# Recurrence front taken by halves, and key loads of the last attention held behind the maxima's parts

## The chip, the cores and the metric

The kernel runs on one core of one Trainium2 chip. The metric is device time in microseconds (us) from start to end of one launch; lower is better. Before the change three runs took 472.57, 471.54 and 463.07 us, the median is 471.54 us. All durations below come from one profiled execution that took 467.2 us, of which the span from first to last instruction is 465.5 us.

## What is computed

Six pre-norm residual blocks on x (8 batches, 100 tokens, 256 features), with a context of 8 x 361 x 256: block 0 is attention over the batch axis with a position term, block 1 cross attention, block 2 a mixture of eight experts with capacity, block 3 a gated recurrence, block 4 cross attention with 16 heads of 16, block 5 a ternary linear layer. The two blocks that matter here, cut:

```
# block 3
a_proj, i_proj, v = split(layernorm(x) @ W_aiv, 3)       # each 1024 wide
a = sigmoid(a_proj + decay_bias); i = sigmoid(i_proj)
u = sqrt(max(1 - a*a, 1e-8)) * (i * v)
h[t] = a[t]*h[t-1] + u[t]                                # written in chunks of 64 with floors
x = x + h @ W_mix + b_mix
# block 4
q, k, v = projections of layernorm(x), ctx, ctx          # 16 heads
x = x + softmax(where(mask, q k^T / 4, -inf)) v @ Wo^T + bo
```

## The kernel before

The program is written by hand, one instruction stream for each engine, with semaphores between them. Each engine works strictly in the order of its stream; SP, ACT and POOL also start DMAs, and such a start takes the engine's place in its stream like any instruction.

**Block 3.** The 1024 channels lie in 8 groups j of 128. For each j three products are made by TensorE (`aiv`, L1299): w=0 gives a, w=1 gives i, w=2 gives v, each in two halves g of four batches (400 columns), one bank for each half. `AIV` sets the order (0,0), (1,0), (0,1), (0,2), (2,0), (1,1), (1,2), (3,0) and on. The halves g=0 of the first three products run before the second half of the normalised x is transposed (L1046) and copied out by ScalarE (`xt_out`, L811). ScalarE then takes sigmoids (`gate`, L929 and L931), squares (L938) and, for two groups together, roots (L942); sigmoid and root stand in different function tables, so each change of kind costs an ACT_TABLE_LOAD. VectorE does, for each j, `decay` (clamp L1710, one column L1713, scan L1716), `gated` (L1724, L1727) and `inputs` (L1700, scan L1703). GpSimd (POOL) makes rstd (`rsqrt`, L639) and sets the pad columns (L744 to L749) that gates and scans need.

**Between the blocks.** `mix` (L1327) multiplies the states with W_mix. The queries of block 4 are made for pairs p of batches: `x_tr` (L1347), `x_out` (L967), `q_mm` (L1357), `q_out` (L981, L985), a split in three bf16 parts (for p=0 on VectorE, else `split_query` on POOL, L760 to L763), stores to DRAM (L557) and loads in another layout (`load_queries`, L431), all of these by SP except part 0 of p=0 and p=1, which ACT loads. ACT waits for the store of that part before it goes on.

**Block 4.** Keys of batch b stand in slot b % 4: `key_ones` (L443) fills three constant rows of a slot once, `load_keys` (L449 six times, L452 once, 1.09 MB) brings parts and mask. Slot 1 is loaded by ACT, slots 0, 2 and 3 by SP, batches 4 to 7 by POOL. Ahead of the first product of the block TensorE waits for `ks_one` of all four slots:

```python
            pe.wait_ge(qs_one[0], 16)
            pe.wait_ge(ks_one, 16 * KSLOTS)
```

From there on a table `PLAN` lays the work on ticks, 16 for each batch b: `maxima` (L1402, row maximum of the scores, eight units on the even ticks from 16b), row maxima by VectorE (L1797), split of the maxima in parts on POOL (L781 to L784), `parts` (L1415, their transpose, tick 16b+21), a copy by ACT (L1012), `load_maxima` (L438, three small DMAs on SP into the rows of the queries, semaphore `nm_ld`), `scores` (L1433, from tick 16b+28; its first unit waits for `nm_ld`), exponentials (L1005), `weighted` (L1448), `sums_tr` (L1462) and the output projection (L1057). The first unit of `maxima(b)` waits for the keys of b. TensorE has nothing it may take ahead of these waits.

Of the kernel before, what the change touches and what calls it, by code (L numbers as in the profile page):

```python
# [32 lines left out]
ALU = mybir.AluOpType  # L33
# [12 lines left out]
G = 2  # L46
GB = B // G
# [29 lines left out]
def build(nc, a, out):  # L77
    ctx = ExitStack()
    with ctx:
# [254 lines left out]
        q4_first = sem("q4_first")  # L334
        uu_used = sem("uu_used")
        q4_out = sem("q4_out")
        q4_split = sem("q4_split")
# [150 lines left out]
        def _(sp):  # L488
# [100 lines left out]
            load_keys(sp, 0)  # L589
            sp.wait_ge(state, RT)  # L590
            key_ones(sp, 2)
            load_keys(sp, 2)
            query_ones(0, 1)
            queries_through(0)
            key_ones(sp, 3)
            load_keys(sp, 3)
            queries_through(1)
            for b in range(B):
# [18 lines left out]
        def _(pool):  # L617
# [17 lines left out]
                    allow_small_or_imprecise_dtypes=True).then_inc(consts, 1)  # L635
            def rsqrt(L):
                for g in range(G):
                    pool.wait_ge(var_ready, G * ln(L) + g + 1)
                    gp.tensor_tensor(rstd[:, GB * g:GB * g + GB], ve[:, GB * g:GB * g + GB], mhalf[:],  # L639
                                     ALU.pow).then_inc(rstd_ready, 1)  # L640
# [93 lines left out]
            for b in range(B):  # L734
# [3 lines left out]
                ).then_inc(gat[b], 16)  # L738
            rsqrt(3)

# [7 lines left out]
            gp.memset(BT[0][:, :, 0:1], 1.0 / FLOOR)  # L748
            gp.memset(BT[1][:, :, 0:1], 1.0 / FLOOR).then_inc(pads, 1)  # L749
            bias(3)  # L750

# [23 lines left out]
            for b in range(B):  # L775

                i = b % 2
                pool.wait_ge(mx_out, PAIRS * (b + 1))
                if b >= 2:
                    pool.wait_ge(np_tr, b - 1)  # L780
                link(gp.tensor_copy(NP[:, i, 0], NM[:, i]))  # L781
                link(gp.tensor_tensor(NM[:, i], NM[:, i], NP[:, i, 0], ALU.subtract))
                link(gp.tensor_copy(NP[:, i, 1], NM[:, i]))
                gp.tensor_tensor(NP[:, i, 2], NM[:, i], NP[:, i, 1], ALU.subtract).then_inc(np_ready, 1)  # L784
                if b == 0:
                    split_query(2)
                    bias_pair(0)
                    bias_pair(1)
                    rsqrt_pair(3)
                elif b == 1:  # L790
                    split_query(3)
                    bias_pair(2)
                    bias_pair(3)
                if b >= 2 and b + 2 < B:

                    pool.wait_ge(st_mm, HG * NJ * (b - 1))
                    load_keys(pool, b + 2)
            rsqrt(5)
# [3 lines left out]
        def _(act):  # L802
# [115 lines left out]
            side("gather")  # L918
            xt_out(xn_tr, 3 * G, xt_ready)
            act.wait_ge(pads, 1)  # L920

            def gate(j, w):
                dst = (DEC, UU)[w]
                act.wait_ge(aiv_mm, AT[j, w] + 1)
                for g in range(G):
                    src = PS[2 * aiv_pair(j, w) + g][:, 0:GC].rearrange("p (b t) -> p b t", b=GB)
                    o = dst[:, j, GB * g:GB * g + GB, 1:TP]
                    if w == 0:
                        ins = sc.activation(o, src, ACT.Sigmoid, bias=CB[:, C_DEC + j:C_DEC + j + 1])  # L929
                    else:  # L930
                        ins = sc.activation(o, src, ACT.Sigmoid)  # L931
                ins.then_inc(sig, 1)

# [9 lines left out]

            gate(0, 0)
            for j in range(RT):
                if j + 1 < RT:
                    gate(j + 1, 0)
                gate(j, 1)
                if j == 0:
                    square(0)  # L950
                if j + 1 < RT:
                    square(j + 1)
                if j % 2 == 0:
                    root(j)
                    root(j + 1)
# [78 lines left out]
        def _(pe):  # L1034
# [271 lines left out]
            pe.wait_ge(xt_ready, 3 * KT * G + KT)  # L1306
            for i in range(3):
                aiv(i, 0)
            transposes(3 * B, 1)
# [181 lines left out]
        def _(dve):  # L1491
# [205 lines left out]
            def inputs(j):  # L1697
# [6 lines left out]
                                     ).then_inc(state, 1)  # L1704

            def decay(j):
                a_t = DEC[:, j, :, 1:TP]
                bt = BT[j % 2]
                dve.wait_ge(sig, SIG_AT[j, 0])
                v.tensor_scalar(a_t, a_t, FLOOR, 1.0, ALU.max, ALU.min).then_inc(clamped, 1)  # L1710
                dve.wait_ge(clamped, j + 1)

                v.tensor_scalar(bt[:, :, 1 + CHUNK:2 + CHUNK], DEC[:, j, :, 1 + CHUNK:2 + CHUNK],  # L1713
                                1.0 / FLOOR, None, ALU.mult).then_inc(reset64, 1)
                dve.wait_ge(reset64, j + 1)
                v.tensor_tensor_scan(flat(CD[j % 2]), flat(DEC[:, j]), flat(bt), 0.0, ALU.mult, ALU.max  # L1716
                                     ).then_inc(cdec, 1)

# [10 lines left out]

            dve.wait_ge(pads, 1)  # L1730
            decay(0)
            for j in range(RT):
# [127 lines left out]
```

## Time and profile before

| | before |
|---|---|
| median of three runs | 471.54 us |
| runs | 463.07, 471.54, 472.57 us |
| profiled execution, its span | 467.2 us, 465.5 us |
| mean granted TensorE clock | 0.941 |
| PE busy (share of span) | 408.8 us (88%) |
| DVE busy | 261.9 us (56%) |
| ACT busy | 171.1 us (37%) |
| POOL busy | 134.8 us (29%) |

PE is TensorE, PEld its weight loads, DVE VectorE, ACT ScalarE, POOL GpSimd; SPq, ACTq and POOLq are DMA starts on those queues. A timeline row gives start, duration, engine, line, operation, output and input, the number of instructions and, in brackets, how long the engine was idle before it and who ended the idle time. A landing time runs from the start of a DMA to the last of its data. Stretches of a timeline overlap a little at their ends, since matmul ends are modelled.

### The profile page before, as it was taken

Reading aid. Unit: us, or ns where it says so; the run is one execution under the profiler, and the core shown is the slowest. Engines: PE = TensorE matmul, PEld = TensorE weight load, DVE = VectorE, ACT = ScalarE, POOL = GpSimd, SP = SyncE. Lnnn points to the kernel's source line nnn. Section 1 sums busy time; section 2 is a strip of 40 time slices with the busy share of each in tenths; the row PEclk is TensorE's granted clock in tenths of the full one; section 3 lists DMA queues with packets and bytes.
Section 4 is the critical chain, followed back from the end, with each engine's and each line's share of the span. In section 5 each row is a group of like instructions: output and inputs, shape, how many; then the busy total and the mean of one; then the engine's idle time right before and its main releaser. Section 6 shows DMA issues by size and latency. Waiting matters only on the chain.

```text
span 465.5 us, 7422 instructions
## 1 busy us (share of the span) xinstructions
PE 408.8 (88%) x2936; PEld 272.9 (59%) x2936; DVE 261.9 (56%) x483; ACT 171.1 (37%) x349; POOL 134.8 (29%) x185
## 2 busy tenths in 40 slices
PE   1999976976999998399889999988989898999976
PEld 1556643634566875287645555566756665666655
DVE  5048558798024553011736999973685475677323
ACT  0450530000453224132329466601144564556740
POOL 4720039232754104801660000000251651230100
PEclk9999999997999997779989999999985897999999
DMA  8993003000111598412200000097721073430002
GB/s 238 382 250 97 1 1 96 0 0 1 48 48 49 175 357 359 125 55 74 64 1 0 2 0 0 1 197 162 171 62 51 8 201 70 99 100 2 4 2 70
DMA packets 32829, 42.17 MB, mean 91 GB/s; under 512 B 7692, under 2 KB 29112, under 8 KB 32398
## 3 DMA queue, kind: packets, MB, share of 16 engines
q1 hardware_dynamic: 29877, 34.18, 25.1%
q0 software_dynamic: 2304, 5.76, 4.8%
q10 hardware_dynamic: 614, 1.77, 1.8%
q8 instruction: 23, 0.38, 0.4%
q14 instruction: 11, 0.09, 0.1%
HBM read 33.00 MB, written 8.98 MB: 90 GB/s over the span
## 4 chain that ended last, share of the span: by engine, by line
PE 52%; DVE 18%; DMA 8%; POOL 8%; issue 6%; ACT 6%; SPq 1%; ACTq 0%; DVEq 0%; POOLq 0%
PE banks L1057 5%; PE banks L1448 5%; PE banks L1112 4%; PE banks L1433 4%; PE banks L1402 3%; PE banks L1086 3%; DMA RC<-NT 3%; DVE RA L481 3%; PE banks L1046 2%; PE banks L1327 2%; PE banks L1137 2%; PE banks L1218 2%; PE banks L1236 2%; PE banks L1279 2%; DVE RC L1612 2%
## 5 line engine op out<-in xcount | busy, mean ns | idle before, releaser
L1797 DVE TENSOR_REDUCE NM<-banks 100x2 f32<-100x722 f32 x64 | 56.7, 904 | 30.5 <-PE banks L1402 30.0
L1299 PE MATMUL banks<-XT,RBG 128*128 128x400 f32 x192 | 66.7, 510 | 2.1 <-ACT XT L811 2.1
L1299 PEld LDWEIGHTS banks<-XT,RBG 128*128 128x128 f32 x192 | 37.1, 194 | 30.8 <-issue 3.1
L1005 ACT ACTIVATE CT<-banks 128x400 f32<-128x400 f32 (+1 forms) x72 | 35.8, 504 | 32.9 <-PE banks L1433 31.5
L811 ACT ACTIVATE XT<-banks 128x800 f32<-128x800 f32 x12 | 10.0, 838 | 77.2 <-PE banks L1046 77.1
L1327 PE MATMUL banks<-W,RC 128*100 128x256 f32 x128 | 30.7, 379 | 1.2 <-DVE RC L1703 1.2
L1046 PE MATMUL banks<-identf,XN 100*128 100x100 f32 x96 | 14.7, 309 | 17.9 <-DVE XN L1515 10.0
L754 POOL TENSOR_TENSOR rstd<-ve,mhalf 100x2 f32<-100x2 f32 x4 | 2.8, 703 | 89.2 <-DVE ve L1765 89.2
L1086 PE MATMUL banks<-CT,W 128*128 128x361 f32 x64 | 24.5, 536 | 1.9 <-ACT SELT L833 1.9
L1448 PE MATMUL banks<-CT,RV 128*17 128x100 f32 (+1 forms) x576 | 26.2, 274 | 0.0
L1185 PE MATMUL banks<-RC,SELT 128*128 128x400 f32 x64 | 23.7, 516 | 2.7 <-DVE RC L1598 2.4
L1558 DVE TENSOR_TENSOR RC<-RV 128x800 f32<-128x800 f32 x16 | 15.3, 999 | 18.1 <-ACT RV L853 15.7
L639 POOL TENSOR_TENSOR rstd<-ve,mhalf 100x4 f32<-100x4 f32 x10 | 10.6, 1063 | 50.3 <-DVE ve L1510 50.3
L1327 PEld LDWEIGHTS banks<-W,RC 128*100 128x100 f32 x128 | 21.0, 167 | 6.8 <-DVE RC L1703 1.6
L1046 PEld LDWEIGHTS banks<-identf,XN 100*128 100x128 f32 x96 | 12.2, 173 | 21.1 <-issue 10.3
L677 POOL TENSOR_TENSOR RA<-RA 128x722 f32<-128x722 f32 x6 | 9.1, 1510 | 52.3 <-ACT RA L833 52.3
L1501 DVE BATCH_NORM_STATS2 st<-X 100x6 f32<-100x256 f32 x48 | 19.5, 423 | 6.6 <-DMA X<-in_x 5.5
L1097 PE MATMUL banks<-W,CT 128*128 128x256 f32 (+1 forms) x96 | 21.8, 385 | 0.5 <-DVE RC L1686 0.5
L1686 DVE TENSOR_TENSOR RC<-banks,RC 100x256 f32<-100x256 f32 x8 | 3.4, 426 | 32.7 <-PE banks L1288 32.7
L1097 PEld LDWEIGHTS banks<-W,CT 128*128 128x128 f32 (+1 forms) x96 | 17.9, 188 | 4.5 <-DVE RC L1686 0.9
L1057 PE MATMUL banks<-W,RA 128*100 128x256 f32 x32 | 10.3, 453 | 11.5 <-DVE X L1540 7.0
L1185 PEld LDWEIGHTS banks<-RC,SELT 128*128 128x128 f32 x64 | 12.4, 197 | 12.5 <-DVE RC L1598 3.0
(241 smaller groups left out, 846.2 us busy)
## 6 DMA issues: line engine op xcount, KB each, us to landing
RA<-in_L_ffn_W SPq DMA_DIRECT2D x2, 2048.0 KB, 12.2
k_parts<-RA SPq DMA_DIRECT2D x18, 180.5 KB, 3.7
RBG<-in_L_attn_W_aiv SPq DMA_DIRECT2D x1, 3072.0 KB, 16.2
CT<-in_ctx_t SPq DMA_DIRECT2D x2, 1444.0 KB, 11.4
RA<-k_parts SPq DMA_DIRECT2D x12, 180.5 KB, 6.3
RBG<-k_parts POOLq DMA_DIRECT2D x12, 180.5 KB, 4.1
RA<-k_parts POOLq DMA_DIRECT2D x12, 180.5 KB, 3.9
RBG<-in_ctx SPq DMA_DIRECT2D x2, 1024.0 KB, 17.7
```

The costliest lines, as they stand in the source:

```text
L1005: sc.activation(P4[slot][0:n, g * HG * T:(g + 1) * HG * T], PS[4 + w % 2][0:n, 0:HG * T], ACT.Exp).then_inc(st_exp, 1)
L1046: ins = nc.tensor.transpose(PS[2 * g + k][:, j * T:j * T + T], XN[:, b, k * P:(k + 1) * P], identf[0:T, 0:T])
L1057: ins = mm(bank[0:T, 0:D], lhs(k), rhs(k), start=(k == 0), stop=(k == KT - 1))
L1086: ins = mm((lo, hi)[m][:, 0:S], W4[:, 0, k, m * P:(m + 1) * P], CT[:, k, b * S:(b + 1) * S], start=(k == 0), stop=(k == KT - 1))
L1097: ins = mm(o, CT[:, k, b * S + s0:b * S + s0 + n], W4[:, 1, k, :], start=(k == 0), stop=(k == KT - 1))
L1112: ins = mm(PS[4 + i % 2][:, 0:GC], W0[:, w, k, m * P:(m + 1) * P], XT[:, k, GC * g:GC * g + GC], start=(k == 0), stop=(k == KT - 1))
L1185: ins = mm(PS[2 * (u % 3) + g][:, 0:GC], SELT[:, u], AL[:, GB * g:GB * g + GB].rearrange("p s t -> p (s t)"), start=True, stop=True)
L1299: ins = mm(PS[2 * aiv_pair(j, w) + g][:, 0:GC], WA[:, k, c:c + P], XT[:, k, GC * g:GC * g + GC], start=(k == 0), stop=(k == KT - 1))
L1327: ins = mm(PS[MIX_BANK[p]][0:T, b % 2 * D:b % 2 * D + D], UU[:, j, b, 1:TP], WMIX[:, j, :], start=(j == 0 and b % 2 == 0), stop=(j == RT - ...
L1448: ins = mm(PS[6][32 * c:32 * c + VW, g * T:g * T + T], V4[0:n, NJ * b + j, h, :], P4[(NJ * b + j) % PSLOTS][0:n, h * T:h * T + T], start=( ...
L1501: v.bn_stats(st6[:, b], X[:, b]).then_inc(stats_done, 1)
L1797: v.tensor_reduce(NM[:, b % 2, 2 * i:2 * i + 2], PP[w % 2][0:T, :, 0:S], AX.X, ALU.max, negate=True).then_inc(mx_out, 1)
```

## The change

Three things are changed. (1) In block 3 the sigmoid and the clamp and scan of a are done by halves g for j=0 and j=1: TensorE signals `aiv_half` after the g=0 halves of the first two products, ScalarE does those two half gates between the two copies of x, VectorE scans them by four batches. A one-column sigmoid ahead of the first copy sets the table, and POOL does the pads between its two rstd steps. (2) On SP the first two query pairs come ahead of slots 2 and 3. (3) On POOL the key loads of batches 4 to 7 wait for `nm_ld` of the batch two before, and the split of the last query pair and the bias of the last two pairs come after the loads of batch 4.

```diff
@@ SP
             sp.wait_ge(state, RT)
+            query_ones(0, 1)
+            queries_through(0)
             key_ones(sp, 2)
             load_keys(sp, 2)
-            query_ones(0, 1)
-            queries_through(0)
+            queries_through(1)
             key_ones(sp, 3)
             load_keys(sp, 3)
-            queries_through(1)
@@ POOL
-            rsqrt(3)
+            rsqrt(3, 0)
...
             gp.memset(BT[1][:, :, 0:1], 1.0 / FLOOR).then_inc(pads, 1)
+            rsqrt(3, 1)
             bias(3)
...
-                elif b == 1:
+                if b >= 2 and b + 2 < B:
+
+                    pool.wait_ge(st_mm, HG * NJ * (b - 1))
+                    pool.wait_ge(nm_ld[b % 2], 16 * 3 * (b // 2 + 1))
+                    load_keys(pool, b + 2)
+                if b == 2:
                     split_query(3)
                     bias_pair(2)
                     bias_pair(3)
-                if b >= 2 and b + 2 < B:
-
-                    pool.wait_ge(st_mm, HG * NJ * (b - 1))
-                    load_keys(pool, b + 2)
@@ ACT
-            xt_out(xn_tr, 3 * G, xt_ready)
+            sc.activation(BQ16[:, 0:1], BQ16[:, 0:1], ACT.Sigmoid)
+            xt_out(xn_tr, 3 * G, xt_ready, [0])
             act.wait_ge(pads, 1)
...
-            gate(0, 0)
+            for j in range(2):
+                gate(j, 0, [0])
+            xt_out(xn_tr, 3 * G, xt_ready, [1])
+            for j in range(2):
+                gate(j, 0, [1])
             for j in range(RT):
-                if j + 1 < RT:
+                if 1 < j + 1 < RT:
                     gate(j + 1, 0)
@@ PE
-            for i in range(3):
-                aiv(i, 0)
+            for n in range(3):
+                ins = aiv(n, 0)
+                if n < 2:
+                    ins.then_inc(aiv_half, 1)
@@ DVE
+            for j in range(2):
+                dve.wait_ge(sig_half, j + 1)
+                reset_scan(j, 0)
             decay(0)
```

`reset_scan(j, g)` is the old body of `decay` (clamp, one column, scan) on four batches, or on all eight for j from 2 on.

**SP, from the end of block 3 to the first maxima's parts, before** (RA and RC hold queries and keys, `ones_d` the constant, `k_parts` and `q_parts` the stored parts, NT the maxima's parts):

```order
L443 DMA RA<-ones_d 3x5776 [waits state]
L449 DMA RA<-k_parts 16x2x2888 x6
L452 DMA RA<-mask_d 1x16x361
L564 DMA RA<-ones_d 1x3200
L557 DMA q_parts<-WX 128x2x200 [waits q4_first]
...
L443 DMA RA<-ones_d 3x5776
L449 DMA RA<-k_parts 16x2x2888 x6
L452 DMA RA<-mask_d 1x16x361
L557 DMA q_parts<-WX 128x2x200 [waits q4_first]
L557 DMA q_parts<-WX 128x2x200 [waits q4_split1] x2
L564 DMA RC<-ones_d 1x3200 [waits uu_used]
```

The second `L443 DMA RA<-ones_d 3x5776`, the ones of slot 3, stands ahead of the stores of query pair 1. After the change the same stretch reads:

```order
L559 DMA q_parts<-WX 128x2x200 [waits q4_first]
L559 DMA q_parts<-WX 128x2x200 [waits q4_split1] x2
L566 DMA RC<-ones_d 1x3200 [waits uu_used]
L433 DMA RC<-q_parts 16x2x1600 [waits q_st1]
L433 DMA RC<-q_parts 16x2x1600
L433 DMA RC<-q_parts 16x2x1600 [waits q_st2]
L445 DMA RA<-ones_d 3x5776
L451 DMA RA<-k_parts 16x2x2888 x6
L454 DMA RA<-mask_d 1x16x361
L440 DMA RA<-NT 1x16x100 [waits np_out]
```

The ones of slot 3 have moved behind the whole of query pair 1, with its waits for `q4_split1`, `uu_used`, `q_st1` and `q_st2`.

**TensorE, at the first maxima, after the change** (L1341 is `mix`, L1416 is `maxima`):

```order
L1341 MATMUL banks<-W,RC 100x256
L1341 MATMUL banks<-W,RC 100x256 [waits state] x4
L1416 MATMUL banks<-RBG,RA 100x361 [waits ks_ld0,qs_ld0,ks_one,q4_out,qs_one0,consts]
L1416 MATMUL banks<-RBG,RA 100x361
L1341 MATMUL banks<-W,RC 100x256 [waits state]
```

Order and waits here are those of before; the four `mix` above the wait are the ones that signal `uu_used`.

**POOL, after the parts of batch 2's maxima, after the change** (RBG is slot 0, CT and WX are query pair 3, X the residual):

```order
L787 TENSOR_TENSOR NP<-NM,NP 100x16 [waits pool_link]
L451 DMA RBG<-k_parts 16x2x2888 [waits nm_ld0,st_mm]
L451 DMA RBG<-k_parts 16x2x2888 x5
L454 DMA RBG<-mask_d 1x16x361
L763 TENSOR_TENSOR CT<-CT,WX 128x400 [waits q4_out]
L764 CAST WX<-CT 128x400 [waits pool_link]
L766 TENSOR_TENSOR WX<-CT,WX 128x400 [waits q4_split1]
L774 TENSOR_TENSOR X<-X,RB 100x512 [waits xn_ready] x2
L784 CAST NP<-NM 100x16 [waits np_tr,mx_out]
```

Before, the first load had `[waits st_mm]` alone, and the split and the bias stood ahead of batch 2's parts.

## Rows read from the trace of the kernel before

**Rows 1.** The page, chain that ended last, by engine.

```profile
PE 52%; DVE 18%; DMA 8%; POOL 8%; issue 6%; ACT 6%; SPq 1%; ACTq 0%; DVEq 0%; POOLq 0%
```

**Rows 2.** Timeline of DVE in block 3: start us, us, engine, line.

```profile
254.80 0.58 DVE L1710 TENSOR_SCALAR RA<-RA 128x800 f32<-128x800 f32 x1 [2.54 <-ACT RA L929]
...
303.94 0.96 DVE L1724 TENSOR_TENSOR RC<-RC,banks 128x800 f32<-128x800 f32 x1
...
307.01 1.84 DVE L1703 TENSOR_TENSOR_SCAN RC<-RA,RC 128x808 f32<-128x808 f32 x1
```

**Rows 3.** Timeline of ACT, block 3 and the query hand-over.

```profile
242.65 1.28 ACT L929 ACT_TABLE_LOAD   x1 [1.75 <-PE banks L1299]
...
245.86 0.92 ACT L931 ACTIVATE RC<-banks 128x400 f32<-128x400 f32 x2
...
248.29 0.88 ACT L938 ACTIVATE CT<-RA 128x808 f32<-128x808 f32 x1 [0.75 <-DVE RA L1710]
...
322.74 1.87 ACTq L431 DMA_DIRECT2D RA<-q_parts  x3
```

**Rows 4.** Timeline of PE, block 3 to the first maxima.

```profile
240.95 60.72 PE L1299 MATMUL banks<-XT,RBG 128*128 128x400 f32 x180 [0.99 <-ACT XT L811]
...
325.21 1.62 PE L1357 MATMUL banks<-XT,W 128*128 128x200 f32 x8 [1.46 <-ACT XT L967]
...
330.99 0.47 PE L1402 MATMUL banks<-RBG,RA 97*100 97x361 bf16 x2
```

**Rows 5.** Timeline of SP's queue, slots 2 and 3 and query pair 1.

```profile
309.18 4.13 SPq L449 DMA_DIRECT2D RA<-k_parts  x6
...
324.93 0.46 SPq L443 DMA_DIRECT2D RA<-ones_d  x1
...
336.67 2.08 SPq L431 DMA_DIRECT2D RC<-q_parts  x3
```

**Rows 6.** Chain that ended last, in order of time: start us, us, what.

```profile
342.99 0.57 SPq L438
...
344.24 1.75 DMA RA<-NT
...
371.36 0.50 SPq L438
```

**Rows 7.** Timeline of POOL in block 4.

```profile
367.26 2.51 POOL L771 TENSOR_TENSOR X<-X,RB 100x512 f32<-100x512 f32 x2
...
408.31 3.00 POOL L449 DMA_DIRECT2D RA<-k_parts  x6
411.30 0.50 POOL L452 DMA_DIRECT2D RA<-mask_d  x1
```

**Rows 8.** Timeline of PE in block 4.

```profile
370.82 0.23 PE L1415 MATMUL banks<-identb,NP 100*48 100x100 bf16 x1 [1.21 <-POOL NP L784]
...
390.28 0.35 PE L1433 MATMUL banks<-RC,RA 100*128 100x100 bf16 x4 [1.60 <-DMA RC<-NT]
...
398.92 0.23 PE L1415 MATMUL banks<-identb,NP 100*48 100x100 bf16 x1
...
404.53 0.34 PE L1433 MATMUL banks<-RC,RBG 100*128 100x100 bf16 x4
...
406.59 0.51 PE L1402 MATMUL banks<-RA,RC 97*100 97x361 bf16 x2
...
410.43 0.23 PE L1415 MATMUL banks<-identb,NP 100*48 100x100 bf16 x1
```

**Rows 9.** DMA starts from 408 to 412 us, time to landing last.

```profile
RA<-mask_d POOLq DMA_DIRECT2D x1, 11.3 KB, 4.5
```

**Rows 10.** Waits from 300 us on: total us, times, longest.

```profile
PE banks L1433 <- DMA RC<-NT: 2.3, 3, 1.6
```

**Rows 11.** Windows: us, busy of PE, PEld, DVE, ACT, POOL, then PEclk, DMA share, GB/s.

```profile
76.00:80.00 4.00, 0.01 (x1) 0.00 (x0) 3.63 (x4) 0.00 (x0) 3.84 (x4) 1.00 0.15 39
80.00:84.00 4.00, 3.49 (x7) 2.23 (x8) 0.00 (x0) 0.00 (x0) 2.37 (x4) 0.57 0.00 0
392.00:394.00 2.00, 2.00 (x17) 1.05 (x16) 0.91 (x1) 1.00 (x2) 0.31 (x2) 0.50 0.00 0
```

More of the change, by code:

```diff
@@ L335, in build @@
         uu_used = sem("uu_used")
+        aiv_half = sem("aiv_half")
+        sig_half = sem("sig_half")
         q4_out = sem("q4_out")
@@ L635, in _, with rsqrt @@
                     allow_small_or_imprecise_dtypes=True).then_inc(consts, 1)
-            def rsqrt(L):
-                for g in range(G):
+            def rsqrt(L, *groups):
+                for g in groups or range(G):
                     pool.wait_ge(var_ready, G * ln(L) + g + 1)
@@ L918, in _, with gate @@
             side("gather")
-            xt_out(xn_tr, 3 * G, xt_ready)
+            sc.activation(BQ16[:, 0:1], BQ16[:, 0:1], ACT.Sigmoid)
+            xt_out(xn_tr, 3 * G, xt_ready, [0])
             act.wait_ge(pads, 1)
-            def gate(j, w):
+            def gate(j, w, groups=range(G)):
                 dst = (DEC, UU)[w]
-                act.wait_ge(aiv_mm, AT[j, w] + 1)
-                for g in range(G):
+                if groups == [0]:
+                    act.wait_ge(aiv_half, AT[j, w] + 1)
+                else:
+                    act.wait_ge(aiv_mm, AT[j, w] + 1)
+                for g in groups:
                     src = PS[2 * aiv_pair(j, w) + g][:, 0:GC].rearrange("p (b t) -> p b t", b=GB)
@@ L931, in gate @@
                         ins = sc.activation(o, src, ACT.Sigmoid)
-                ins.then_inc(sig, 1)
+                ins.then_inc(sig_half if groups == [0] else sig, 1)
             def square(j):
@@ L1704, in inputs, with reset_scan @@
                                      ).then_inc(state, 1)
+            def reset_scan(j, g):
+                b0, n = (0, B) if g is None else (GB * g, GB)
+                a = DEC[:, j, b0:b0 + n]
+                bt = BT[j % 2][:, b0:b0 + n]
+                ins = v.tensor_scalar(a[:, :, 1:TP], a[:, :, 1:TP], FLOOR, 1.0, ALU.max, ALU.min)
+                if g == 0:
+                    link(ins)
+                else:
+                    ins.then_inc(clamped, 1)
+                    dve.wait_ge(clamped, j + 1)
+                ins = v.tensor_scalar(bt[:, :, 1 + CHUNK:2 + CHUNK], a[:, :, 1 + CHUNK:2 + CHUNK],
+                                      1.0 / FLOOR, None, ALU.mult)
+                if g == 0:
+                    link(ins)
+                else:
+                    ins.then_inc(reset64, 1)
+                    dve.wait_ge(reset64, j + 1)
+                ins = v.tensor_tensor_scan(flat(CD[j % 2][:, b0:b0 + n]), flat(a), flat(bt), 0.0, ALU.mult, ALU.max)
+                if g == 0:
+                    link(ins)
+                else:
+                    ins.then_inc(cdec, 1)
             def decay(j):
-                a_t = DEC[:, j, :, 1:TP]
-                bt = BT[j % 2]
                 dve.wait_ge(sig, SIG_AT[j, 0])
[L1710 to L1717, printed above, removed]
+                reset_scan(j, 1 if j < 2 else None)
             def gated(j):
```

## The prediction

> **What bounds the kernel now.** I read the chain that ended last first: over half of it is TensorE [rows 1], so what counts is when TensorE is made to wait. Then, for the stretches that the change touches, the timelines by engine. In block 3 VectorE is the bound: from the clamp of group 2 at 254.80 to the last scan, which ends at 308.85, it has no idle time, and the one wait inside the block is the 2.54 us ahead of that clamp, for ScalarE's gate [rows 2]. TensorE's products run without a gap from 240.95 to 301.67 (60.72 us for 45 half products, 1.35 us each) [rows 4], so VectorE, whose last multiply starts at 303.94, can come forward by 2.3 us at most before the last product binds. In block 4 TensorE is the bound. The reader should see that it waits there for little: three times for the maxima's parts, 2.3 us together [rows 10], and 1.21 us for POOL [rows 8]. What is not waited for now, but nearly, is the keys: that is where the change works.
>
> **Part 1, halves of a: -1.2 us.** VectorE gets the first halves of two clamps and scans done while it now idles, but its next wait is for ScalarE's gate of group 2, so that chain decides. Now the table load at 242.65 costs 1.28 us and the gate of i starts at 245.86; after the change that gate can start when the third product's second half is there, 240.95 + 3 x 1.35 = 245.0, plus 0.3 until ScalarE sees it (my allowance): 0.56 us sooner. The 0.75 us that the second square waits for VectorE's clamp goes too [rows 3]. Sum 1.3, less 0.1 for handover: 1.2 us, all of it inside the 2.3 us of room above. Bounds: 0 if the gate of group 2 is bound otherwise, 2.3 if the whole room is used. The extra small instructions lie in VectorE's idle time before 245 us; the early sigmoid and the pads lie in idle time of their engines ahead of the same products. Without that cover the table load would cost its 1.28 us [rows 3] as before.
>
> **Part 2, SP's order: +7.3 us, with part 1 and the next saving inside.** Slot 2's loads (started at 309.18, 4.13 us) ran while SP had nothing else. Taken out from ahead of the first queries, they leave the stores alone on the engines; ACT, which holds `x_out(1)` behind loads started at 322.74 [rows 3], gets there sooner, and TensorE's 1.46 us wait for it [rows 4] goes. So TensorE reaches the wait in front of the first maxima 2.7 us earlier, at 330.99 - 2.7 = 328.3. But that wait wants the ones of slot 3. They were started at 324.93, and now come behind the loads of query pair 1, which were started at 336.67 and took 2.08 us, to 338.75 [rows 5]. Those hang on the same chain (mix, normalisation, POOL's split, store), so they shift by 2.7 as well: 336.05. Start 0.46 us, landing 1.75 us as the small DMA of [rows 6]: 338.3. The first maxima start 338.3 - 331.0 = 7.3 us later than before. Below: if the stores, no longer mixed with slot 3's keys, land a microsecond sooner, +6.3. Above: a landing of 4.5 us as in [rows 9], +10.0. Queued behind the wait are all maxima, the rest of mix, and through them VectorE, ACT and the output; TensorE has no other work, so nothing hides it. The wait cannot be met by luck: SP stands at `uu_used`, which the last four mix before the wait signal, and has a load with two landings in it still to do.
>
> After 10 us of idling the clock will be down. After the empty stretch 76 to 80 it was granted at 0.57 for the next 4 us [rows 11], that is mostly 1.2 GHz instead of 2.4, which loses at most half of 3.5 us: +1.7 (0 to 3.3, twice as long).
>
> **Part 3a, POOL's split and bias moved: -1.2 us.** Now they end at 369.77 [rows 7] and hold up the parts of batch 2, for which TensorE waits 1.21 us [rows 8]. After the move SP's queries of pair 3 come later and sit ahead of batch 3's maxima, but they end before these are ready, by part 3b.
>
> **Part 3b, keys behind the maxima's parts: +11.3 us.** The keys of b+2 may start when the parts of b have landed. From the transpose (370.82, [rows 8]) to SP's first start (371.36) are 0.54 us, from the first start at 342.99 to the landing of the third at 345.99 are 3.0 us [rows 6]: 3.5. Then POOL starts six loads and the mask (408.31 to 411.30), and the mask lands 4.5 us after its start [rows 7, 9]: 7.5. Together 11.1 us after the transpose of b the keys are there. TensorE reaches the first maxima of b+2 after 406.59 - 398.92 = 7.7 us of work [rows 8]. So it stalls 3.4 us, at b+2 = 4, 5, 6 and 7, and as each stall shifts the next transpose too, it is paid four times: 13.6 us. Against that stand the 2.3 us of waits for parts, which end [rows 10]. Bounds: with a key landing of 8.2 us, half a microsecond more than here, +13; if keys land 1.5 us sooner with the engines to themselves, +5.3.
>
> The Trainium skill, page "DMA: Bandwidth & Descriptors", section "Anatomy of one DMA", fits a POOL transfer as about 2 us and its bytes by 436 GB/s. For 1.09 MB that would be 4.5 us in place of 7.5, and the stalls would shrink to 0.4 us each (an estimate from the page). The trace does not agree: seven starts and the last landing took 7.5 us.
>
> **Part 3c, the clock: +2.7 us.** A wait of 1.60 us (before 390.28) is followed by 0.50 of the clock [rows 8, 11]. What it costs: from the first scores to the next transpose took 398.92 - 390.28 = 8.64 us there and 410.43 - 404.53 = 5.90 us at full clock, 2.7 us more. Four stalls of 3.4 us could bring four such stretches (10.9 us) or none; I take half, 5.5, less the one that is there now: +2.7 (-2.7 to +8.2).
>
> **Sum.** 7.3 + 1.7 - 1.2 + 11.3 + 2.7 = +21.8 us on the execution of 467.2 us: 489.0 us. That execution is 4.3 us below the median of the runs shown, 471.54; I keep the sum as it is, since the executions differ by 9 us among themselves. About 2% (9.4 us) is what a measurement of this kernel can tell from no change.
>
> **Rivals.**
> Keys in time: the loads, no longer mixed with the small DMAs and stores, finish within the 7.7 us; this happens if landing after POOL's first start takes 4.2 us or less. Then part 3b is -2.3 and 3c -2.7, and the sum is 7.3 + 1.7 - 1.2 - 5.0 = +2.8: 470 us, which is not slower. For it: nothing else would then be on the engines, and the first key starts wait for nobody. Against it: 7.5 us measured. The Trainium skill's fit on the page "DMA: Bandwidth & Descriptors" points to this case (4.5 us, nearly within the limit). Chance 0.13.
> Ones in time: the stall of part 2 does not arise. Then the savings of 2.7 us stand alone, and 3a to 3c add 12.8: +10.1, 477 us. Against it stands the order of SP's queue. Chance 0.07.
> Clock: every stall is followed by a half-speed stretch, and the restart in part 2 by a long one. Part 3c is +8.2 and the restart 3.3: +28.9, 496 us. For it: 1.6 us of waiting was enough once. Chance 0.22.
> As forecast, 480 to 494 us: 0.5. Something that gives back more than the stalls take, such as half-speed stretches that vanish together with keys in time: 0.05, some 460 us. The rest, 0.03, is above.
>
> **Chances.** Faster by over 2%: 0.05. Within 2%: the keys in time, and half of the ones in time, 0.17. Slower: 0.78. The range 474 to 503 leaves out the keys in time and the odd ends.
>
> **What would show it.** In the profile after: the clamp of group 2 near 253.6 us and the last scan's end near 307.7; no idle time of TensorE before `q_mm(1)`; then an idle stretch of about 10 us before the first maxima, ended by the ones of slot 3 or by nothing named, and a clock near half for the first microseconds behind it; no wait of TensorE for NT; four waits of some 3.4 us at the first maxima of batches 4 to 7 for the mask or the key parts; each of these batches 3.4 us longer than batch 6, which loads no keys. I am wrong if TensorE goes from the last mix straight into the maxima, if the key loads land within 5 us of POOL's first start, or if these batches take no longer than batch 6.

## Result: 5.5% slower, and the profile after

| | before | after |
|---|---|---|
| median | 469.83 us (10 runs, 460.63 to 478.76) | 497.43 us (10 runs, 485.4 to 501.39) |
| ratio | | 1.0547 (95%: 1.0462 to 1.0633) |
| profiled execution, its span | 467.2 us, 465.5 us | 492.8 us, 490.7 us |
| mean granted TensorE clock | 0.941 | 0.903 |
| PE busy | 408.8 us (88%) | 420.1 us (86%) |

Medians take in all runs; a ratio compares only the fast runs of each kernel (those within 1.5% of its fastest), so that the two can differ, for small effects even in sign.

The chain that ended last, on the page of the changed kernel:

```profile
PE 66%; DVE 9%; POOL 8%; DMA 7%; issue 6%; ACT 3%; SPq 1%; POOLq 0%; DVEq 0%; ACTq 0%
```

TensorE's share of the chain went from 52% [rows 1] to 66%. Its busy time rose by 11.3 us though it computes the same, at a lower mean clock: I put that part down to the clock and the rest to waiting. Timeline of PE after (columns as in [rows 4]); L1311 is the block 3 product, L1341 `mix`, L1371 `q_mm`, L1416 `maxima`, L1429 `parts`, L1476 `sums_tr`, here that of batch 7:

```profile
235.58 5.88 PE L1311 MATMUL banks<-XT,RBG 128*128 128x400 f32 x12 [1.08 <-ACT XT L815]
243.13 60.72 PE L1311 MATMUL banks<-XT,RBG 128*128 128x400 f32 x180 [0.99 <-ACT XT L815]
...
324.33 1.52 PE L1371 MATMUL banks<-XT,W 128*128 128x200 f32 x8
325.69 4.48 PE L1341 MATMUL banks<-W,RC 128*100 128x256 f32 x20
340.50 0.81 PE L1416 MATMUL banks<-RBG,RA 97*100 97x361 bf16 x2 [10.34 <-issue]
...
381.06 0.22 PE L1429 MATMUL banks<-identb,NP 100*48 100x100 bf16 x1
...
392.44 0.84 PE L1416 MATMUL banks<-RBG,RC 97*100 97x361 bf16 x2 [3.63 <-DMA RBG<-mask_d]
...
398.89 0.28 PE L1429 MATMUL banks<-identb,NP 100*48 100x100 bf16 x1
...
410.78 0.51 PE L1416 MATMUL banks<-RBG,RC 97*100 97x361 bf16 x2 [1.17 <-DMA RBG<-mask_d]
...
414.35 0.23 PE L1429 MATMUL banks<-identb,NP 100*48 100x100 bf16 x1
...
425.29 0.51 PE L1416 MATMUL banks<-RA,RC 97*100 97x361 bf16 x2 [3.20 <-DMA RA<-mask_d]
...
430.61 0.28 PE L1429 MATMUL banks<-identb,NP 100*48 100x100 bf16 x1
...
442.38 0.51 PE L1416 MATMUL banks<-RA,RC 97*100 97x361 bf16 x2
...
471.83 0.92 PE L1476 MATMUL banks<-PICK,WQK 128*100 128x68 f32 x8 [0.62 <-ACT WQK L1030]
```

`q_mm(1)` at 324.33 waits for nothing (1.46 us in [rows 4]); the first maxima stand idle for 10.34 us; the first maxima of batches 4, 5 and 6 wait 3.63, 1.17 and 3.20 us for the mask, the last DMA of their keys, and batch 7 (442.38) not at all. The queue of SP says what the 10.34 us are:

```profile
328.51 5.47 SPq L559 DMA_DIRECT2D q_parts<-WX  x3
334.03 0.32 SPq L566 DMA_DIRECT2D RC<-ones_d  x1
335.43 1.85 SPq L433 DMA_DIRECT2D RC<-q_parts  x3
337.32 0.46 SPq L445 DMA_DIRECT2D RA<-ones_d  x1
```

The ones of slot 3 start at 337.32, 12.4 us later than in [rows 5], and TensorE starts 3.2 us behind that. POOL's queue gives the time of the keys:

```profile
385.12 3.14 POOL L451 DMA_DIRECT2D RBG<-k_parts  x6 [6.23 <-DMA RC<-NT]
388.21 0.54 POOL L454 DMA_DIRECT2D RBG<-mask_d  x1
...
403.68 2.99 POOL L451 DMA_DIRECT2D RBG<-k_parts  x6 [8.93 <-PE banks L1447]
...
418.31 3.12 POOL L451 DMA_DIRECT2D RA<-k_parts  x6 [7.06 <-DMA RC<-NT]
...
434.67 2.98 POOL L451 DMA_DIRECT2D RA<-k_parts  x6 [10.94 <-DMA RC<-NT]
```

385.12 is 4.1 us behind the transpose at 381.06, and the maxima start 7.3 us behind 385.12: 11.4 us in all. The second row names TensorE's scores as what ended the wait; but the scores of batch 1, which the older wait is for, had ended by 386.7, where those of batch 2 begin, so that here too the wait is the new one. Windows of the clock after (columns as in [rows 11]):

```profile
338.00:340.00 2.00, 0.00 (x0) 0.00 (x0) 0.00 (x0) 0.00 (x0) 0.00 (x0) 0.50 0.69 189
...
342.00:344.00 2.00, 2.00 (x7) 1.45 (x6) 1.17 (x2) 0.00 (x0) 0.00 (x0) 0.50 0.78 196
344.00:346.00 2.00, 2.00 (x10) 1.52 (x10) 1.64 (x2) 0.00 (x0) 0.00 (x0) 0.84 0.04 9
...
394.00:396.00 2.00, 2.00 (x16) 1.76 (x15) 0.95 (x4) 0.65 (x2) 0.60 (x3) 0.50 0.62 195
...
404.00:406.00 2.00, 2.00 (x14) 1.20 (x13) 0.00 (x0) 0.50 (x1) 2.00 (x5) 0.50 0.53 153
406.00:408.00 2.00, 2.00 (x30) 1.35 (x28) 1.24 (x2) 0.65 (x2) 1.16 (x3) 0.98 1.02 240
...
428.00:430.00 2.00, 2.00 (x30) 1.30 (x34) 1.00 (x2) 0.58 (x2) 0.00 (x0) 0.50 0.00 0
...
438.00:440.00 2.00, 2.00 (x17) 1.22 (x16) 1.06 (x2) 0.50 (x1) 0.14 (x1) 0.50 0.96 231
```

Behind the 10.34 us TensorE works at half speed (1.2 GHz) until about 344.6. Behind each of the two waits of over 3 us, a busy TensorE is granted half speed for some 13 us (to 406 and to 440).

The way from 465.5 to 490.7 us, by what stands in both traces:

| | before | after | later by |
|---|---|---|---|
| products of block 3, the run of 180 | 240.95 | 243.13 | 2.2 |
| last scan ends | 308.85 | 309.55 | 0.7 |
| first maxima | 330.99 | 340.50 | 9.5 |
| first maxima of batch 6 | 406.59 | 425.29 | 18.7 |
| `sums_tr` of batch 7 | 448.12 | 471.83 | 23.7 |
| end of the span | 465.5 | 490.7 | 25.2 |

### The profile page after: what moved, and what is told of

Read it like the earlier page. It is cut to its first block, busy times and chain, and to the rows that moved or that the text cites. A ratio compares the mean times of both kernels' runs of the same rounds, so it can differ in the third digit from the quotient of the medians.

```text
span 490.7 us, 7435 instructions
## 1 busy us (share of the span) xinstructions
PE 420.1 (86%) x2936; PEld 281.3 (57%) x2936; DVE 267.5 (55%) x489; ACT 171.5 (35%) x350; POOL 135.0 (28%) x185
## 4 chain that ended last, share of the span: by engine, by line
PE 66%; DVE 9%; POOL 8%; DMA 7%; issue 6%; ACT 3%; SPq 1%; POOLq 0%; DVEq 0%; ACTq 0%
PE banks L1311 14%; PE banks L1341 5%; PE banks L1462 5%; PE banks L1069 5%; PE banks L1416 4%; PE banks L1447 4%; PE banks L1124 4%; PE banks L1098 3%; DVE RA L483 2%; PE banks L1149 2%; PE banks L1230 2%; PE banks L1058 2%; PE banks L1248 2%; PE banks L1291 2%; DMA RBG<-mask_d 2%
## 5 line engine op out<-in xcount | busy, mean ns | idle before, releaser
L1311 PE MATMUL banks<-XT,RBG 128*128 128x400 f32 x192 | 66.6, 509 | 2.1 <-ACT XT L815 2.1
L1311 PEld LDWEIGHTS banks<-XT,RBG 128*128 128x128 f32 x192 | 37.1, 194 | 30.7 <-issue 2.8
L1058 PE MATMUL banks<-identf,XN 100*128 100x100 f32 x96 | 15.9, 320 | 20.2 <-DVE XN L1529 10.7
L1341 PE MATMUL banks<-W,RC 128*100 128x256 f32 x128 | 31.6, 390 | 0.0
L1462 PE MATMUL banks<-CT,RV 128*17 128x100 f32 (+1 forms) x576 | 27.7, 288 | 0.0
L1197 PE MATMUL banks<-RC,SELT 128*128 128x400 f32 x64 | 24.7, 538 | 2.7 <-DVE RC L1612 2.4
L1098 PE MATMUL banks<-CT,W 128*128 128x361 f32 x64 | 23.4, 516 | 1.9 <-ACT SELT L837 1.9
L1341 PEld LDWEIGHTS banks<-W,RC 128*100 128x100 f32 x128 | 21.8, 173 | 5.5 <-issue 0.2
L641 POOL TENSOR_TENSOR rstd<-ve,mhalf 100x4 f32<-100x4 f32 x10 | 10.7, 1065 | 49.6 <-DVE ve L1524 49.6
L1416 PE MATMUL banks<-RA,RC 97*100 97x361 bf16 x64 | 20.1, 405 | 3.3 <-DMA RA<-mask_d 3.2
## 6 DMA issues: line engine op xcount, KB each, us to landing
RBG<-in_L_attn_W_aiv SPq DMA_DIRECT2D x1, 3072.0 KB, 15.8
CT<-in_ctx_t SPq DMA_DIRECT2D x2, 1444.0 KB, 11.4
```

Source lines behind the costliest of these rows:

```text
L1058: ins = nc.tensor.transpose(PS[2 * g + k][:, j * T:j * T + T], XN[:, b, k * P:(k + 1) * P], identf[0:T, 0:T])
L1098: ins = mm((lo, hi)[m][:, 0:S], W4[:, 0, k, m * P:(m + 1) * P], CT[:, k, b * S:(b + 1) * S], start=(k == 0), stop=(k == KT - 1))
L1197: ins = mm(PS[2 * (u % 3) + g][:, 0:GC], SELT[:, u], AL[:, GB * g:GB * g + GB].rearrange("p s t -> p (s t)"), start=True, stop=True)
L1311: ins = mm(PS[2 * aiv_pair(j, w) + g][:, 0:GC], WA[:, k, c:c + P], XT[:, k, GC * g:GC * g + GC], start=(k == 0), stop=(k == KT - 1))
L1341: ins = mm(PS[MIX_BANK[p]][0:T, b % 2 * D:b % 2 * D + D], UU[:, j, b, 1:TP], WMIX[:, j, :], start=(j == 0 and b % 2 == 0), stop=(j == RT - ...
L1416: ins = mm(PP[w % 2][0:T, c, 0:S], queries(ROW_MAX, h, b), KS[b % KSLOTS][0:ROW_MAX, h, :], start=True, stop=True)
```

## Experiments

Ratios are against the kernel before on the same chip, whose medians were 471.13 (group 1, 13 runs), 472.0 (group 2, 7 runs) and 467.91 us (group 3, 29 runs). Chips differ between the groups, and a median that is compared across them ("under the changed kernel") carries that difference.

### Group 1: each part alone, in the kernel before

**Halves of a alone** (the changed kernel, with SP's order and POOL's block 4 as before).

> The kernel before with part 1 of the change alone (halves of a, early sigmoid table, pads between the two rstd steps); SP and POOL's block 4 as before. Theory of the prediction: the clamp of group 2 comes 1.2 us sooner and nothing else moves, 466 us on the profiled execution of before's 467.2. Rival from the trace of after: the pads, set at the same time as VectorE's first normalisation, double it (2.68 us for four in place of 1.38), so that the transposes and with them the whole block start 1.3 us later; the part is then worth nothing, 467 us, and the four normalisations of batches 0 to 3 take about 2.7 us.

Measured: 468.92 us (466.54 to 472.07, 10 runs); ratio 1.0129 (1.0041 to 1.0218), while the medians differ by -2.2 us: no gain is shown. One row of VectorE's timeline stood out, the four normalisations of the first half:

```profile
231.61 2.79 DVE L1528 TENSOR_SCALAR XN<-X,mv,rstd 100x256 f32<-100x256 f32 x4 [0.50 <-POOL rstd L641]
```

In the kernel before they take half of it; there the second four, beside which the pads (POOL's memsets) then lay, are the long ones:

```profile
230.41 1.38 DVE L1515 TENSOR_SCALAR XN<-X,mv,rstd 100x256 f32<-100x256 f32 x4 [0.40 <-POOL rstd L639]
...
235.11 2.54 DVE L1515 TENSOR_SCALAR XN<-X,mv,rstd 100x256 f32<-100x256 f32 x4 [1.13 <-POOL rstd L639]
```

If POOL's memsets slow VectorE, part 1 has moved them to the four that TensorE's first products wait for. The last kernel of group 2 and the first of group 3 test that.

**SP's order alone**, in the kernel before:

```diff
             sp.wait_ge(state, RT)
+            query_ones(0, 1)
+            queries_through(0)
             key_ones(sp, 2)
             load_keys(sp, 2)
-            query_ones(0, 1)
-            queries_through(0)
+            queries_through(1)
             key_ones(sp, 3)
             load_keys(sp, 3)
-            queries_through(1)
```

> The kernel before with SP's order of after alone. Theory: TensorE idles about 10 us ahead of the first maxima until the ones of slot 3 land, the first maxima start 8 to 9 us later than before, and the stretch behind them runs at a lower clock for some 4 us: +9 us, 476 us and 2% slower. Rival: the stall is an effect of parts 1 and 3 together, and alone the order costs under 2 us.

Measured: 479.07 us (475.05 to 491.37, 4 runs), ratio 1.0195 (1.0085 to 1.0305), 7.9 us between the medians. PE's timeline:

```profile
339.10 0.81 PE L1402 MATMUL banks<-RBG,RA 97*100 97x361 bf16 x2 [9.97 <-issue]
```

The stall is that of the whole change. Part 2 does it, without the other parts.

**The wait for the maxima's parts alone**, in the kernel before:

```diff
                     pool.wait_ge(st_mm, HG * NJ * (b - 1))
+                    pool.wait_ge(nm_ld[b % 2], 16 * 3 * (b // 2 + 1))
                     load_keys(pool, b + 2)
```

> The kernel before with one line more, the wait of POOL's key loads for the landed maxima's parts of the batch two before. Theory: waits of 3 to 4 us at the first maxima of batches 4 to 7 where the clock is full and less where it is low, no wait for the parts of the maxima; +11 to +14 us, 478 to 481 us, 2 to 3% slower. Rival (keys in time): the loads land within 5 us once nothing else is on the DMA engines, the time is then that of before or 2 to 5 us less.

Measured: 486.94 us (482.36 to 494.13, 5 runs), ratio 1.0319 (1.023 to 1.0409), 15.8 us between the medians. PE's timeline, first maxima of batches 4 to 7:

```profile
387.15 0.84 PE L1403 MATMUL banks<-RBG,RC 97*100 97x361 bf16 x2 [5.85 <-DMA RBG<-mask_d]
...
405.68 0.51 PE L1403 MATMUL banks<-RBG,RC 97*100 97x361 bf16 x2 [1.39 <-DMA RBG<-mask_d]
...
421.55 0.51 PE L1403 MATMUL banks<-RA,RC 97*100 97x361 bf16 x2 [0.31 <-DMA RA<-mask_d]
...
436.06 0.84 PE L1403 MATMUL banks<-RA,RC 97*100 97x361 bf16 x2 [3.20 <-DMA RA<-mask_d]
```

This one wait costs most. The stalls are again unequal, 10.8 us in sum. The first is longer than in the changed kernel because the keys landed 9.5 us behind POOL's first start (377.62), not 7.3. Half speed follows the 5.85 us (383.6 to 400.7) but also the 1.39 us (407.5 to 417.8).

**POOL's split and bias behind the loads, no new wait**, in the kernel before:

```diff
-                elif b == 1:
+                if b >= 2 and b + 2 < B:
+
+                    pool.wait_ge(st_mm, HG * NJ * (b - 1))
+                    load_keys(pool, b + 2)
+                if b == 2:
                     split_query(3)
                     bias_pair(2)
                     bias_pair(3)
-                if b >= 2 and b + 2 < B:
-
-                    pool.wait_ge(st_mm, HG * NJ * (b - 1))
-                    load_keys(pool, b + 2)
```

> The kernel before with the split of query pair 3 and the bias of the last two pairs moved behind the key loads of batch 4, without the wait for the maxima's parts. Theory: the 1.21 us that TensorE waits for the transpose of batch 2's parts go, -1 us, 466 us, no difference that can be measured. Rival: the later split holds SP at the stores of query pair 3, and the maxima's parts of batch 3 behind them come late; then TensorE waits 2 us or more at the scores of batch 3, and the sum is +1 us or more.

Measured: 464.29 us (455.86 to 467.17), 6.8 us between the medians. The four runs spread over 11 us, so it is a gain in direction only. In the trace TensorE's 1.21 us wait for POOL [rows 8] is gone. The four differences of the medians make -2.2 + 7.9 + 15.8 - 6.8 = +14.7 us, where the whole change makes +27.6. Whether the gap of 12.9 us is the scatter of so few runs or an interaction of the parts, these runs don't decide. So the two costs were also taken back out of the changed kernel.

### Group 2: taking the costs out of the changed kernel

**The ones of slots 2 and 3 first.**

```diff
             sp.wait_ge(state, RT)
             query_ones(0, 1)
+            key_ones(sp, 2)
+            key_ones(sp, 3)
             queries_through(0)
-            key_ones(sp, 2)
             load_keys(sp, 2)
             queries_through(1)
-            key_ones(sp, 3)
             load_keys(sp, 3)
```

> The changed kernel with one thing put right on SP: the ones of slots 2 and 3 are stored right behind the ones of query pair 0, ahead of both query pairs; the keys of slots 2 and 3 stay where the change put them. Theory: the 10.3 us of idling ahead of the first maxima go, and the restart at half clock with them, -9 to -12 us against the changed kernel, 2 to 3% slower than before at most. Rival: TensorE then waits there for something else on the same queue (query pair 0 or keys of slot 0), and only a part of the 10 us comes back.

Measured: 480.33 us (478.67 to 483.8, 4 runs), ratio 1.026 (1.0165 to 1.0355), 17 us under the changed kernel. No idle time stands ahead of the first maxima. A smaller wait came in its place, for the first maxima's parts, which now come behind slot 3's loads on SP, and the key waits stayed:

```profile
346.51 0.85 PE L1447 MATMUL banks<-RA,RBG 100*128 100x100 bf16 x8 [2.97 <-DMA RA<-NT]
...
376.54 0.84 PE L1416 MATMUL banks<-RBG,RC 97*100 97x361 bf16 x2 [4.00 <-DMA RBG<-mask_d]
...
382.63 0.22 PE L1429 MATMUL banks<-identb,NP 100*48 100x100 bf16 x1
...
394.88 0.84 PE L1416 MATMUL banks<-RBG,RC 97*100 97x361 bf16 x2 [4.50 <-DMA RBG<-mask_d]
...
427.32 0.84 PE L1416 MATMUL banks<-RA,RC 97*100 97x361 bf16 x2 [3.34 <-DMA RA<-mask_d]
```

These stalls don't alternate as in the changed kernel: batch 5 waits 4.50 us, more than batch 4. The clock says why. Behind the 4.00 us it was back at full speed at about 382.1, just ahead of the transpose at 382.63 that starts the next chain:

```profile
380.00:382.00 2.00, 2.00 (x27) 1.29 (x24) 0.94 (x2) 0.50 (x1) 0.00 (x0) 0.50 0.20 54
382.00:384.00 2.00, 2.00 (x39) 1.30 (x36) 0.95 (x2) 1.25 (x3) 0.00 (x0) 0.98 0.00 0
```

Behind the 4.50 us it stayed at half until about 409.4, beyond the next transpose at 401.32, and batch 6 didn't wait.

**The new wait taken out** (slots are still guarded by `st_mm`):

```diff
                     pool.wait_ge(st_mm, HG * NJ * (b - 1))
-                    pool.wait_ge(nm_ld[b % 2], 16 * 3 * (b // 2 + 1))
                     load_keys(pool, b + 2)
```

> The changed kernel without the wait of POOL's key loads for the maxima's parts; all else as changed. Theory: the waits at the first maxima of batches 4 to 7 (3.6, 1.2, 3.2 us in the trace of after) go, waits for the maxima's parts of up to 1.6 us come back; -8 to -14 us against the changed kernel, so some 2 to 3% slower than before. Rival: the waits at the key loads only replaced time that the clock gives back, and the time stays within 3 us of the changed kernel.

Measured: 480.92 us (477.08 to 481.05, 4 runs), ratio 1.0243 (1.0154 to 1.0333), 16.5 us under the changed kernel. All mask waits are gone; the stall ahead of the first maxima and 2.3 us of waits for NT (RC) in three pieces are there:

```profile
342.27 0.81 PE L1415 MATMUL banks<-RBG,RA 97*100 97x361 bf16 x2 [10.38 <-issue]
...
457.54 0.92 PE L1475 MATMUL banks<-PICK,WQK 128*100 128x68 f32 x8 [0.62 <-ACT WQK L1029]
```

**Both.**

> Both repairs: ones of slots 2 and 3 early, and no wait for the maxima's parts; part 1, the order of queries and keys and the later split stay. Theory: -2.5 to -4 us against before (1.5 us ahead of the second query product, 1.2 us for the split, up to 1.2 us of part 1), 463 to 465 us where before has 467; under 1%, hard to measure. Rival: slots 2 and 3, whose keys now come later, hold up maxima of batch 2 or 3, or the pads' cost eats part 1, and the time is that of before.

Measured: 467.05 us (466.43 to 468.26, 4 runs), ratio 0.997 (0.9895 to 1.0045). With the two undone, no difference from before is left: they carry the whole slowdown. Undone singly they give back 17 and 16.5 us, both together 30.4, so here they nearly add up.

**Both, and the pads behind the normalisations.** Against the last kernel one line:

```diff
+            pool.wait_ge(xn_ready, 3 * B + GB)
             gp.memset(DEC[:, :, :, 0:1], 0.0)
             gp.memset(UU[:, :, :, 0:1], 0.0)
```

> As both repairs, and POOL's pads wait for the first four normalisations. Theory that the pads slow VectorE's normalisation: the four take 1.4 us again in place of 2.7, block 3's products start 1.3 us sooner, -1 us more. Rival: the normalisation is slowed by something else and stays at 2.7 us.

Measured: 459.88 us (459.63 to 460.44, 4 runs), ratio 0.9816 (0.9745 to 0.9887). VectorE's normalisations:

```profile
229.80 1.38 DVE L1529 TENSOR_SCALAR XN<-X,mv,rstd 100x256 f32<-100x256 f32 x4 [0.40 <-POOL rstd L641]
...
234.52 1.38 DVE L1529 TENSOR_SCALAR XN<-X,mv,rstd 100x256 f32<-100x256 f32 x4 [1.14 <-POOL rstd L641]
```

The row is as the theory has it. But 7 us between two kernels is much for 1.3 us of work. In the two profiled executions, 7.6 us apart, most of it is the clock: the kernel with early pads ran at half speed from 387.0 to 400.6 us, behind a wait of 1.16 us for NT, which loses up to half of 13.6 us; the one with late pads did not fall to half anywhere between 350 and 438 us. So both were measured again, in group 3.

### Group 3: what part 1 and the pads are worth

**Halves alone, with the pads behind the normalisations.**

> Part 1 alone as in the earlier run, with POOL's pads waiting for the first four normalisations of block 3. Theory (pads set beside VectorE's normalisation slow it): the four normalisations take 1.4 us, not 2.8, block 3's first product follows their start 1.4 us sooner, and the whole is 1 to 3 us faster than part 1 with early pads (468.9 us). Rival: the slow normalisation has another cause and stays, or the pads now come late for the first half gate and the gain is lost there.

Measured: 472.86 us (468.81 to 478.0, 6 runs), ratio 1.0175 (1.0093 to 1.0257). The normalisations take 1.38 us, and the first product starts 3.0 us behind their start, where it was 4.5 us with the pads beside them:

```profile
232.66 1.38 DVE L1529 TENSOR_SCALAR XN<-X,mv,rstd 100x256 f32<-100x256 f32 x4 [0.50 <-POOL rstd L641]
```

The mechanism holds: from the start of the normalisations to the end of the last scan it took 75.9 us, against 79.0 with the pads beside them and 78.4 in the kernel before. The gain in the whole that I had expected did not come. From the last scan's end to the first maxima it took 26.5 us, against 24.6 and 22.1: TensorE waited 2.80 us at `q_mm(1)` (2.20 and 1.46 us in the other two), and behind that worked at half speed until about 332.5 (3.4 us of half speed with early pads, none before). Why this wait grows with the halves stays open. By ratio both kernels with the halves alone are slower than before, by 1.3% and 1.75%.

**SP's repaired order and the later split, without halves**, in the kernel before:

> The kernel before with SP's order repaired (ones of slots 2 and 3 first, then queries ahead of keys) and the later split, without part 1 and without the wait. Theory: -1.5 us for the second query product, -1.2 us for the split, +1.1 us for batch 0's maxima parts, which stand behind the keys of slot 3: -1.6 us, no difference that can be measured. If the best version's gain comes from part 1 with late pads, this one lies 3 to 6 us above it; if it comes from the orders of SP and POOL, it equals it.

Measured: 461.03 us (457.5 to 468.71, 12 runs), ratio 0.9952 (0.9892 to 1.0013).

**The two best once more, 12 runs each.**

> The version with both repairs again, beside the one with late pads on the same chip. Theory: the pads' slowing of the normalisation is worth 1.3 us, so the two differ by 1 to 2 us; the 7 us seen between them before is mostly what the clock does after. Rival: the 7 us come again.

Measured: 464.34 us (456.12 to 469.33), ratio 0.9922 (0.9849 to 0.9995).

> The fastest version again. Expected 460 to 465 us, 1 to 2% faster than before, if the first result holds; within 1% of before if that was luck of the clock.

Measured: 461.6 us (455.0 to 473.42), ratio 0.9907 (0.9844 to 0.9971). The 7 us between the two became 2.7 us, with intervals that overlap: that moving the pads saves whole-kernel time is not shown, only that it saves 1.3 us in the row. The version with all repairs reads 0.9% faster than before here and 1.8% in group 2, both smaller than the 2% that the forecast took as measurable. The one without halves lies 0.6 us below it by medians and 0.45% above it by ratios, with intervals that overlap: no gain from the halves is shown, and what gain there is can come from SP's repaired order and the later split alone.

## Why the forecast of 489 us held, step by step

Profiled against profiled, +21.8 us was forecast and +25.6 us came (492.8 against 467.2 us); in medians it is +27.6 us.

**Part 1, forecast -1.2: right in the gate, wrong in its cover.** The clamp of group 2, with what it waits for, in VectorE's timeline after:

```profile
255.53 0.58 DVE L1724 TENSOR_SCALAR RA<-RA 128x800 f32<-128x800 f32 x1 [3.29 <-ACT RA L937]
...
307.71 1.84 DVE L1717 TENSOR_TENSOR_SCAN RC<-RA,RC 128x808 f32<-128x808 f32 x1
```

It stands 12.40 us behind the start of the 180 products (243.13), and 13.85 us in [rows 2, 4]: 1.45 us gained. But those products started 2.2 us later. "The early sigmoid and the pads lie in idle time of their engines" is the step that failed: idle time of POOL, yes, but beside the four normalisations that TensorE waits for, at a price of 1.3 us (2.68 for 1.38 us). The other 1.0 us was there already when the normalisations began (231.38 against 230.41), ahead of the change. The last scan ended at 309.55 and not near 307.7.

**Part 2, forecast +7.3: right.** The idle time was 10.34 us for some 10. The first maxima came 9.5 us later. Of the 2.2 us too many 1.9 are part 1's miss at the last scan (+0.7 for -1.2), 0.3 are its own. Inside, the landing was undersized: from the start of the ones to the first maxima 3.2 us, for 2.2 (a start of 0.46 and the 1.75 of [rows 6]).

**Restart, forecast +1.7: right.** Half speed from 340.50 to about 344.6 costs at most half of it, some 2 us.

**Part 3a, forecast -1.2: right.** The 1.21 us wait is in none of the kernels that move the split into batch 2.

**Parts 3b and 3c, forecast +11.3 and +2.7: their sum near, the split between them wrong.** From the first maxima to `sums_tr` of batch 7 it took 471.83 - 340.50 = 131.3 us, and in the kernel before 448.12 - 330.99 = 117.1:

```profile
448.12 0.92 PE L1462 MATMUL banks<-PICK,WQK 128*100 128x68 f32 x8 [0.62 <-ACT WQK L1018]
```

That is 14.2 us more, where the restart, 3a, 3b and 3c were forecast at 1.7 - 1.2 + 11.3 + 2.7 = 14.5. The chain was sized well: keys there 11.4 us behind the transpose (forecast 11.1; its own terms add up to 11.0), and TensorE's own work between takes 392.44 - 3.63 - 381.06 = 7.75 us (forecast 7.7). "It is paid four times" failed. The stalls were 3.63, 1.17, 3.20 and 0, 8.0 us where 13.6 were forecast. Less the 2.3 us of waits for NT (RC), 5.7 us more were waited, for 11.3. Taking those, the restart of some 2.1 us and the 1.2 us saved by 3a out of the 14.2 leaves 7.6 us that came as slow work, for which I had 2.7. (A wait of 0.93 us for the first parts, RA<-NT, which I had not counted, stayed, at 0.89 us: "no wait of TensorE for NT" did not come true.)

Slow work and stalls are tied together. Where TensorE is at half speed behind the transpose, its work between transpose and next maxima grows, here to 410.78 - 1.17 - 398.89 = 10.7 us and 442.38 - 430.61 = 11.8 us, and the keys, which came about as fast as before, are hidden by it. So a stall is paid either as waiting or as slow work. Three traces with the wait agree. Half speed reached past the next transpose in the changed kernel (to 406.1, 440.2), with the wait alone (to 400.7, 417.8) and with the ones early (to 409.4), and the stalls that followed were 1.17, 0, 1.39, 0.31 and 0 us; where the clock was full at the transpose they were 3.20 to 4.50 us, and 5.85 where the keys took 9.5 us.

How long a stretch at half speed lasts does not follow from the stall: some 6 us of work behind 4.00, 3.34 and (with the wait alone) 3.20 us, 13 to 15 us behind 3.63, 4.50, 5.85 and (in the changed kernel) 3.20, 10 us behind 1.39, none behind 1.17. So that the two misses cancelled is partly luck of this execution. That the stall causes the fall of the clock was not tried apart from the wait; without the wait TensorE was at full speed where batches 4 to 7 begin. Nor is a small stall harmless in the kernel before: there half speed from 346.5 to 363.6 follows a wait of 0.93 us, and from 390.9 to 397.7 the one of 1.60 us; the forecast knew only the second.

The kernel without the wait took 457.54 - 342.27 = 115.3 us for the same stretch, 16.1 less than the changed one; it lacks also the half speed that the kernel before had from 390.9 on. To the end of the span the difference is only 150.2 - 136.7 = 13.5 us, since that kernel was at half speed from 459.4 to 469.7, behind the attention, and the changed one only from 474.3 to 477.8. Behind `sums_tr` the changed kernel took 18.9 us and the one before 17.4: 1.5 us more, about what 3.4 us at half speed lose, and a term that the forecast did not have. One bound was worked out wrongly too: a key landing of 8.2 us is 0.7 us more than 7.5, which makes +14.1 and not +13.

**Rivals.** Keys in time fell: for batch 6, where only POOL's own seven loads were started meanwhile, TensorE still had the mask only 425.29 - 418.31 = 7.0 us behind POOL's first start, above the 4.2 it needed. The fit in the Trainium skill, page "DMA: Bandwidth & Descriptors", section "Anatomy of one DMA", from which I had an estimate of 4.5 us, does not hold for these six loads and the mask taken as one transfer. Ones in time fell with SP's rows. The clock rival (496 us) had the right weight on the clock but wanted four stalls in full as well. By size the result lies between it and my sum.

## What to carry to other kernels

When transfers are made to wait for something that comes late in a stage, compare the chain from that event to the landing with the consumer's own work in between, and count the consumer's slower clock after each stall as part of the price: here 7.6 us of slow work beside 8.0 us of stalls, spread unevenly. When an order on a DMA queue changes, look for the smallest load that a wait for *all* slots needs: a DMA start of 0.46 us held up TensorE for 10 us, and moving it up brought them back. Work put on an idle engine need not be free: look at what the engine of the critical path executes beside it.

## What the runs showed of the hardware that I had not expected

- VectorE's tensor_scalar slows beside POOL's work. Four normalisations took 1.38 us with POOL idle and 2.54 to 2.79 us beside its memsets, in every trace of this study. In the changed kernel one clamp took eleven times as long beside POOL's addition of 4.53 us, and ended 0.2 us behind it:

```profile
239.38 4.21 DVE L1724 TENSOR_SCALAR RA<-RA 128x400 f32<-128x400 f32 x1 [0.62 <-ACT RA L937]
...
244.87 0.37 DVE L1724 TENSOR_SCALAR RA<-RA 128x400 f32<-128x400 f32 x1
```

  POOL's timeline of the same execution:

```profile
238.84 4.53 POOL L669 TENSOR_TENSOR X<-X,RB 100x2048 f32<-100x2048 f32 x1 [1.50 <-DVE XN L1529]
```

  It cost nothing here, since the next thing that VectorE needs is the gate of group 2. Where the clamp started a moment before the addition (238.68 against 238.84, halves with later pads) it took 0.36 us. The Trainium skill, page "SBUF — State Buffer", section "Who interferes with whom", has VectorE and GpSimd share a pair of ports, which tensor_scalar can use on VectorE's side and which whichever starts first holds for its whole instruction. The clamp's rows agree: 4.21 us where it started behind POOL, 0.36 us where it started ahead. I had not weighed that rule when I called the pads free.
- How long TensorE works at half speed behind a wait is not in proportion to the wait: some 13 us behind 3.63 and 3.20 us, 17 us behind 0.93 us, none behind 1.17 us, and 4.1 to 6.3 us behind the idling of 10 us (three traces).
- One program on one core spread by up to 4% between executions (455.0 to 473.42 us in 12 runs of one kernel), and by 0.2% in 4 runs of the same kernel (459.63 to 460.44 us): few runs can look much surer than they are.
